# A transformer layer on eight cores: another order in the first stage, transposes by DMA in the last, and earlier sign loads

## The diff under test

Four things are changed together. In the first stage TensorE and ScalarE follow one list in which the transposes of tile t+1 stand ahead of V of tile t; VectorE takes V out of PSUM four tiles later in its program where it was two; the bf16 tile has four buffers for two, and the transposed blocks have four PSUM banks for two. The loads of weights wait for the constants and for certain tiles of x. In the last stage TensorE's transposes of z and of the third norm's output, and ScalarE's copies of them, are replaced by transposing DMAs on SyncE's queue; `zT` has two buffers, `ln3T` has one. The sign loads are issued by GpSimd, one per step from step 28 of head 14, where SyncE issued all 16 at the start of head 15; VectorE scales one chunk per step from step 22 of head 15, where it was every second step from step 7.

```diff
-    ln1bf = [R2[:, 16384 + i * DM:16384 + (i + 1) * DM] for i in range(2)]
+    ln1bf = [R2[:, b:b + DM] for b in (16384, 18432, 28672, 30720)]
...
+    ta = [t.bitcast(BF16) for t in (zb[0], zb[1], zb[2], sc[2])]
...
-    stage_a = []
-    for t in range(15):
-        stage_a.append(("V", t))
+    order_a = [("T", 0)]
+    for t in range(14):
+        order_a += [("T", t + 1), ("V", t)]
         if t % 4 == 3:
-            stage_a += [("K", t // 4), ("Q", t // 4)]
-    stage_a += [("K", 3), ("Q", 3), ("V", 15)]
-    stage_a += [("NK", 0), ("NQ", 0)]
+            order_a.append(("K", t // 4))
+        if t % 4 == 0 and t > 0:
+            order_a.append(("Q", t // 4 - 1))
+    order_a += [("T", 15), ("K", 3), ("Q", 3), ("V", 14), ("V", 15)]
+    order_a += [("NK", 0), ("NQ", 0)]
+    stage_a = [key for key in order_a if key[0] != "T"]
...
             for half in range(2):
                 e.wait_ge(a_app, 2 * t + half + 1)
-                if t > 0:
-                    e.wait_ge(a_ev, 2 * (t - 1) + half + 1)
+                if t > 1:
+                    e.wait_ge(a_ev, 2 * (t - 2) + half + 1)
...
-                e.wait_ge(c_ze, 2 * i + 2)
+                e.wait_ge(s_zt[i % 2], 16 * (i // 2 + 1))
...
-                e.wait_ge(c_le, 2 * i + 2)
+                e.wait_ge(s_lt, 16 * (i + 1))
...
-            if t - 2 >= 0 and t - 2 < 14:
-                v_evac(0, t - 2, bank_a[("V", t - 2)])
+            if t >= 4:
+                v_evac(0, t - 4, bank_a[("V", t - 4)])
+        v_evac(0, 13, bank_a[("V", 13)])
+        square(0, 0)
         v_evac(0, 14, bank_a[("V", 14)])
-        square(0, 0)
...
-                if h == H - 1 and k >= 7 and k % 2 == 1 and (k - 7) // 2 < NCH:
-                    scale_sign((k - 7) // 2)
+                if h == H - 1 and 22 <= k < 22 + NCH:
+                    scale_sign(k - 22)
...
     def gpsimd(e):
+        e.wait_ge(s_const, 16 * 5)
+        e.wait_ge(s_x[0], 16)
         e.dma_start(wv0, wv_h.ap()[0]).then_inc(s_w0[2], 16)
+        e.wait_ge(s_x[1], 16)
         e.dma_start(wk0, wk_h.ap()[0]).then_inc(s_w0[0], 16)
         e.dma_start(wq0, wq_h.ap()[0]).then_inc(s_w0[1], 16)
+        e.wait_ge(s_x[3], 32)
         e.dma_start(wk1, wk_h.ap()[1]).then_inc(s_wk, 16)
         e.dma_start(wq1, wq_h.ap()[1]).then_inc(s_wq, 16)
+        e.wait_ge(s_x[2], 48)
         e.dma_start(wv1, wv_h.ap()[1]).then_inc(s_wv, 16)
...
+                c = n - (H - 2) * STEPS - 28
+                if 0 <= c < NCH:
+                    if c == 0:
+                        e.wait_ge(k_mm, 4 * H)
+                        e.wait_ge(q_mm, 4 * H)
+                        e.wait_ge(v_mm, 16 * NPAIR)
+                    e.dma_start(R1[:, c * DM:(c + 1) * DM], sg_h.ap()[c]).then_inc(s_bw[c // 4], 16)
...
-            else:
-                e.wait_ge(c_tz, 2 * i)
-            e.dma_start(zraw, zs_h.ap()[i * 128:(i + 1) * 128, :]).then_inc(s_zr, 16)
+            elif i >= 2:
+                e.wait_ge(p_mm, 4 * (i - 1))
+            e.dma_start_transpose(zT[i % 2].rearrange("p (h q) -> p h q", h=H),
+                                  zs_h.ap()[i * 128:(i + 1) * 128, :]).then_inc(s_zt[i % 2], 16)
+
+        def turn_ln3(i):
+            e.wait_ge(p_ln3, i + 1)
+            if i > 0:
+                e.wait_ge(o_mm, 4 * i)
+            e.dma_start_transpose(ln3T.rearrange("p (c q) -> p c q", c=NCH), ln3).then_inc(s_lt, 16)
...
-        for i in range(NT):
+        for i in range(NT + 1):
             if i + 2 < NT:
                 load_z(i + 2)
-            e.wait_ge(o_x3, i + 1)
-            e.dma_start(out_h.ap()[i * 128:(i + 1) * 128, :], s2[i % 2]).then_inc(s_out[i % 2], 16)
-            if i + 3 < NT:
-                load_x2(i + 3)
+            if i < NT:
+                turn_ln3(i)
+            if i > 0:
+                store_out(i - 1)
+                if i + 2 < NT:
+                    load_x2(i + 2)
```

More of the change, by code:

```diff
@@ L119, in build_program @@
     xin = [wsf[:, 0:2048], wsf[:, 2048:4096], wsf[:, 6144:8192]]
-    zraw, zT = WS[:, 8192:10240], WS[:, 10240:12288]
+    zT = [WS[:, 8192:10240], WS[:, 10240:12288]]
     s1 = wsf[:, 8192:10240]
@@ L153, in build_program @@
     sem = nc.alloc_semaphore
-    s_const, s_x = sem("const"), [sem(f"x{i}") for i in range(4)]
+    s_const, s_eye, s_x = sem("const"), sem("eye"), [sem(f"x{i}") for i in range(4)]
     s_w0 = [sem(f"w0{n}") for n in "kqv"]
@@ L161, in build_program @@
     s_bb = sem("bb")
-    s_zr, s_xc, s_out = sem("zr"), [sem(f"xc{i}") for i in range(3)], [sem("out0"), sem("out1")]
+    s_zt, s_lt = [sem("zt0"), sem("zt1")], sem("lt")
+    s_xc, s_out = [sem(f"xc{i}") for i in range(3)], [sem("out0"), sem("out1")]
     a_aggr, a_rstd, a_app, a_tr, a_ev = (sem(n) for n in ("a_aggr", "a_rstd", "a_app", "a_tr", "a_ev"))
@@ L168, in build_program @@
     f_abs, f_sgn, f_mul = sem("f_abs"), sem("f_sgn"), sem("f_mul")
-    c_tz, c_ze, c_tl, c_le = sem("c_tz"), sem("c_ze"), sem("c_tl"), sem("c_le")
     p_mm, p_ev, p_aggr, p_r2, p_x2, p_ag3, p_r3, p_ln3 = (
@@ L209, in transposes_a @@
                 e.wait_ge(a_app, 2 * t + half + 1)
-                if t > 0:
-                    e.wait_ge(a_ev, 2 * (t - 1) + half + 1)
+                if t > 1:
+                    e.wait_ge(a_ev, 2 * (t - 2) + half + 1)
                 for c in range(8):
                     cc = half * 8 + c
-                    ins = e.transpose(tb[half][:, c * 128:(c + 1) * 128],
-                                      ln1bf[t % 2][:, cc * 128:(cc + 1) * 128], eye[:])
+                    ins = e.transpose(ta[2 * (t % 2) + half][:, c * 128:(c + 1) * 128],
+                                      ln1bf[t % 4][:, cc * 128:(cc + 1) * 128], eye[:])
                 ins.then_inc(a_tr, 1)
@@ L298, in weigh @@
             ins.then_inc(t_av, 1)
[L300 to L305, removed]
+        e.wait_ge(s_eye, 16)
+        m = -1
+        for kind, i in order_a:
+            if kind == "T":
+                transposes_a(i)
+                continue
+            m += 1
             if m >= 4:
@@ L315, in tensor @@
                     e.wait_ge(s_w0[0], 16)
-                    e.wait_ge(s_w0[1], 16)
                 e.wait_ge(a_ev, 8 * i + 8)
+            if kind == "Q" and i == 0:
+                e.wait_ge(s_w0[1], 16)
             if kind == "NK":
+                if i == 0:
+                    e.wait_ge(s_const, 16 * 5)
                 e.wait_ge(k_sq, 1)
@@ L374, in proj @@
             for hh in range(H):
-                ins = e.matmul(ringC[s][:], zT[:, hh * 128:(hh + 1) * 128],
+                ins = e.matmul(ringC[s][:], zT[i % 2][:, hh * 128:(hh + 1) * 128],
                                R2[:, hh * DM + s * 512:hh * DM + (s + 1) * 512], start=(hh == 0), stop=(hh == H - 1))
@@ L390, in ffn @@
             ins.then_inc(o_mm, 1)
-        transpose_z(0)
         for i in range(NT + 1):
@@ L395, in tensor @@
                 for s in range(4):
[L396 to L399, removed]
                     proj(i, s)
[L401 to L404, removed]
             if i > 0:
                 for s in range(4):
-                    if s == 3 and i + 1 < NT:
-                        transpose_z(i + 1)
                     ffn(i - 1, s)
@@ L498, in vector @@
             e.memset(V2[i][:, :, :, 128:129], 1.0).then_inc(s_one, 1)
-        done = 0
-        for t in range(NT + 2):
+        for t in range(NT + 1):
             if t < NT:
@@ L510, in vector @@
                 e.wait_ge(a_rstd, u + 1)
-                if u >= 2:
-                    e.wait_ge(a_tr, 2 * (u - 2) + 2)
+                if u >= 4:
+                    e.wait_ge(a_tr, 2 * (u - 4) + 2)
                 for half in range(2):
-                    e.tensor_scalar(ln1bf[u % 2][:, half * 1024:(half + 1) * 1024],
+                    e.tensor_scalar(ln1bf[u % 4][:, half * 1024:(half + 1) * 1024],
                                     xa[u % 4][:, half * 1024:(half + 1) * 1024],
@@ L662, in exponential @@
                          scale=C_ATTN).then_inc(t_exp, 1)
[L664 to L672, removed]
+        e.wait_ge(s_const, 16 * 5)
+        for t in range(2):
+            e.wait_ge(a_aggr, t + 1)
+            rstd_of(t % 3).then_inc(a_rstd, 1)
+        for kind, u in order_a:
+            if kind == "T":
+                t = u + 2
+                if t < NT:
+                    e.wait_ge(a_aggr, t + 1)
+                    if t >= 3:
+                        e.wait_ge(a_app, 2 * (t - 3) + 2)
+                    rstd_of(t % 3).then_inc(a_rstd, 1)
                 for half in range(2):
@@ L675, in scalar @@
                     e.copy(lnT[:, half * 8:half * 8 + 8, u * 128:(u + 1) * 128],
[L676 to L681, removed]
+                           ta[2 * (u % 2) + half][:, 0:1024].rearrange("p (c q) -> p c q", c=8)).then_inc(a_ev, 1)
+            if kind == "K" or kind == "Q":
+                kq_evac(0, kind, u, bank_a[(kind, u)])
         bound(0)
@@ L696, in scalar @@
                     bound(h + 1)
```

(23 more changed lines are left out.)

## What the kernel has to compute

```python
h   = layernorm(x)                                  # mean and variance over 2048
q, k, v = h @ W_Q[n] + b_Q[n], ...                  # 16 heads, 2048 -> 128
s   = q @ k.T / sqrt(128); s = where(causal, s, -1e5)
z   = softmax(s) @ v
x1  = x + layernorm(sum_n z[n] @ W_O[n] + b_O)
bw  = where(w >= 0, 1, -1) * mean(abs(w), axis=1)   # weight by its signs
out = x1 + layernorm(layernorm(x1) @ bw.T + bias)
```

## Where the time went without the edit

| what | value |
|---|---|
| time, median of 3 runs (lowest to highest) | 1620.7 us (1619.92 to 1622.81) |
| time of the profiled execution | 1623.46 us |
| its span on the slowest core | 1621.9 us |
| TensorE matmul busy | 1459.2 us, 90% |
| VectorE busy, ScalarE busy | 678.3 us and 675.9 us, 42% each |
| chain that ended last: TensorE, DMA, VectorE | 88%, 4%, 3% |
| tile of z (512 KB) loaded from DRAM, issue to landing | 7.6 us median of 16 |
| other loads of 512 KB, issue to landing | 6.3 us (wk, median) to 19.7 us (wq0) |
| tile of x (1 MB) loaded in the first stage | 6.0 us median of 16 |

### Profiler output for the unedited kernel

The page is one execution under the profiler, slowest core; times in us unless marked ns, Lnnn a source line. Parts: engine busy times, 40 slices in busy tenths (PEclk is TensorE's granted clock), DMA queues, the critical chain, the costliest instruction groups (busy, mean ns, idle before and its releaser), DMA issues.

```text
span 1621.9 us, 28763 instructions; the slowest of 8 cores (1611.6 to 1621.9 us)
## 1 busy us (share of the span) xinstructions
PE 1459.2 (90%) x9864; PEld 852.3 (53%) x9864; DVE 678.3 (42%) x1346; ACT 675.9 (42%) x1089; POOL 223.3 (14%) x334
## 2 busy tenths in 40 slices
PE   0566799999999999999999999955999999999994
PEld 0444456665665665666566566433444444444441
DVE  1545322444543544442122222133656556556562
ACT  0222355555555555555555555552333323323231
POOL 0000001102101111110110221121021111211212
PEclk9777999999999999999999999976999999999997
DMA  9432112343424424521321676165022131231311
GB/s 200 132 120 78 53 24 59 56 112 102 87 77 117 92 66 108 105 49 22 53 37 21 104 115 98 27 202 152 14 106 90 66 130 66 80 115 66 114 43 52
DMA packets 60427, 138.36 MB, mean 85 GB/s; under 512 B 37376, under 2 KB 38528, under 8 KB 51072
## 3 DMA queue, kind: packets, MB, share of 16 engines
q1 hardware_dynamic: 51936, 101.91, 19.4%
q0 software_dynamic: 8352, 34.61, 13.5%
HBM read 137.55 MB, written 33.55 MB: 105 GB/s over the span
## 4 chain that ended last, share of the span: by engine, by line
PE 88%; DMA 4%; DVE 3%; issue 2%; SPq 1%; ACT 1%; DVEq 1%; POOLq 0%; POOL 0%; ACTq 0%
PE fb L223 27%; PE fb L230 13%; PE zb L295 7%; PE sc L277 7%; PE sc L375 7%; PE sc L388 7%; PE fb L388 7%; PE fb L375 7%; DMA r<-x 2%; PE zb L214 2%; PE sc L230 1%; DVE st L414 1%; DMA zs<-ws 1%; PE zb L350 1%; SPq L822 1%
## 5 line engine op out<-in xcount | busy, mean ns | idle before, releaser
L661 ACT ACTIVATE ws<-sc,mneg 128x512 bf16<-128x512 f32 (+3 forms) x640 | 392.3, 624 | 418.8 <-PE sc L277 415.8
L223 PE MATMUL fb<-r,ws 128*128 128x512 bf16 x1920 | 477.0, 379 | 1.5
L223 PEld LDWEIGHTS fb<-r,ws 128*128 128x128 bf16 x1920 | 184.9, 98 | 173.5 <-issue 5.4
L295 PE MATMUL zb<-ws 128*128 128x129 bf16 x2176 | 232.6, 223 | 20.8 <-DVE ws L463 16.7
L760 POOL TENSOR_TENSOR ws<-ws,tri_sb 128x128 bf16<-128x128 bf16 x256 | 118.1, 465 | 956.0 <-ACT ws L661 955.3
L295 PEld LDWEIGHTS zb<-ws 128*128 128x128 bf16 x2176 | 174.1, 99 | 118.5 <-issue 33.6
L230 PE MATMUL fb<-ws,r 128*128 128x256 bf16 x1792 | 229.6, 273 | 3.5 <-DVE ws L424 3.5
L277 PE MATMUL sc<-ws 128*128 128x512 bf16 (+3 forms) x640 | 225.4, 354 | 3.9 <-ACT ws L661 2.5
L230 PEld LDWEIGHTS fb<-ws,r 128*128 128x128 bf16 x1792 | 173.9, 98 | 43.5 <-issue 7.0
L459 DVE RECIPROCAL rz<-zb 128x2 f32<-128x2 f32 x128 | 21.8, 170 | 338.6 <-PE zb L295 338.6
L628 ACT ACTIVATE rstd<-mv,small_sb 128x1 f32<-128x1 f32 x64 | 18.8, 294 | 281.2 <-DVE mv L416 150.6
(11 more groups left out here) (81 smaller groups left out, 1227.4 us busy)
## 6 DMA issues: line engine op xcount, KB each, us to landing
r<-x SPq DMA_DIRECT2D x16, 1024.0 KB, 6.0
r<-fwt SPq DMA_DIRECT2D x16, 1024.0 KB, 8.4
ws<-x SPq DMA_DIRECT2D x16, 1024.0 KB, 6.9
out<-ws SPq DMA_DIRECT2D x16, 1024.0 KB, 4.7
zs<-ws SPq DMA_DIRECT2D x64, 128.0 KB, 2.9
sg<-r SPq DMA_DIRECT2D x16, 512.0 KB, 4.4
r<-wo POOLq DMA_DIRECT2D x16, 512.0 KB, 13.0
r<-sg SPq DMA_DIRECT2D x16, 512.0 KB, 13.2
```

The costliest lines, as they stand in the source:

```text
L223: ins = e.matmul(bank[:], w[:, c * 128:(c + 1) * 128], lnT[:, c, i * 512:(i + 1) * 512], start=(c == 0), stop=(c == NCH - 1))
L295: ins = e.matmul(zb[u % 3][:, (r % 2) * VW:(r % 2) * VW + 129], P[n % NPT][:, r * 128:(r + 1) * 128], V2[(h // 2) % 2][:, j, h % 2, 0:129] ...
L661: e.activation(P[n % NPT][:, c0:512], sc[n % 3][:, c0:512], AF.Exp, bias=mneg[h % 2][:, 0:1], scale=C_ATTN).then_inc(t_exp, 1)
```

## Forecast, written ahead of the run

VectorE was to set the first stage's pace once TensorE left its loop, with TensorE full in the last stage. Terms: 76 + 28 - 5 + 2 = 101 us less, giving 1520 us, range 1503 to 1575.

## Timing with the edit

Change in run time: -5.5%.

The changed kernel takes 1532.4 us in the median and the kernel before 1620.7 us: 88.3 us less, a ratio of 0.9451 with a 95% interval of [0.9432, 0.9469]. Some executions on this chip were disturbed on half of the cores; medians here leave them out.

A forecast was written before the change was run, and what follows sets the result against it.

The forecast's parts named there:

- the loop between VectorE and TensorE in the first stage: First stage: VectorE's next statistics wait behind V, formed after fresh transposes; later eviction and added buffers make it 4.6 us a tile.
- a granted clock of 0.67 in the loop: First stage, 100 to 120 us before the change: TensorE at 0.67 of its clock, VectorE busy 9.21 of 20 us.
- The size of the first stage: First stage: exponentials start near 121 us instead of 197, 76 us less.
- that premise: First stage: x no longer shares the DMA engines with weights; 20 MB at 231 GB/s need some 90 us.
- The tail behind it: End of the first stage: some 20 us from the tiles' end near 101 us to the first exponentials near 121.
- The last stage: Last stage, TensorE full: without 32 transposes a tile gives back 1.8 us, 28 us in all.
- The strongest way to a slower kernel: Last stage: turning DMAs of 19.7 us, two on one queue, 39.4 us a tile for 29.4; 1705 us, slower at 0.11.
- the 5 us that were put down: Last stage: first and last tiles lie open to the third norm's turning DMA, 5 us back.
- The sign part: End of the heads: early sign loads remove VectorE's 8.4 us store wait, bunched scaling delays last z some 5; 2 remain.

## Afterwards

### Why the prediction was right

1520 us were predicted, in a range of 1503 to 1575 us, and 1532.4 us were measured, 88.3 us less than before where 101 were forecast. The terms, one by one:

- **The main cause is the loop between VectorE and TensorE in the first stage, as forecast.** In the kernel before, VectorE took V of a tile out of PSUM right after it had written the next tile. On TensorE that V stood behind the transposes of the next tile. So VectorE's next statistics waited for V, V for fresh transposes, and these for VectorE: it waited 70.9 us for V in this stage, and 7.6 us after the change. With the whole change but this one place put back, the kernel took 1574.5 us, 42.1 us more, and a tile cost 7.8 to 9.8 us; in the changed kernel it costs 4.82 us while x is there. The forecast was 4.6 us, some 5.5 with everything around it. It named the buffers beside the later place; what they add was not measured.
- **TensorE's clock is a part of the loop and not its cause.** The forecast had seen a granted clock of 0.67 in the loop. With the one place put back, a tile took 7.8 us in a stretch where the clock was 0.99 and up to 9.8 us in one where it was 0.75.
- **The weights behind x are the smaller half of the first stage.** With that alone on the kernel before 23 us were gained (1600.0 us); with that alone taken out of the change only 9.7 us were lost (1542.1 us), because VectorE then wrote a tile every 4.6 us behind the late start, where with x and weights in the new order it took 5.9 us, waits for x among them. The two together brought the first exponential from 197.4 to 128.9 us.
- **The size of the first stage was off: 76 us were forecast and 68.5 came on the slowest cores (66.8 to 75.3 on the eight).** I let the sixteen tiles go at some 5.5 us each from 13 us on, because x would no longer share the DMA engines with the weights, and the 20 MB of both would need some 90 us in all. The step that failed is that premise: the totals were weighed and not the order of arrival. The weights came beside x, a tile of x landed in 10.3 us in the median where before it was 6.0, and VectorE waited 22.2 us for x between tiles, most of it in stretches where the DMA engines were busy for 98% and more of the time. The first tile was written from 16.1 us on and the last was done at 105.7 us, where I had 13 and 101. The tail behind it was 23.2 us for my 20: TensorE, which had fallen behind, still had the last K, Q and two V to form. A reading was wrong as well, without harm to the sum: the tile of x that came to VectorE at 39 us in the kernel before was the second; the first was taken at 7.0 us.
- **The last stage gave 26.1 us where 28 were forecast.** The 512 transposes left TensorE, and the tile of the third norm that a DMA turns in their place, 4.3 us from issue to landing in the median, fits into the proj of some 14 us that it has: TensorE waits for it only for the first tile (2.62 us) and the last (4.73 us). The forecast took a turning DMA to be near a plain load, 7.6 us; the medians were 4.3 and 6.1. The strongest way to a slower kernel, two turning DMAs of 19.7 us in every tile, did not occur. The transposing DMAs alone on the kernel before gained 23 us (1600.2 us).
- **The open place was the seam, and the 5 us that were put down were about right by luck.** They were meant for the first and the last tile of the third norm. The waits there, 2.62 and 4.73 us, are inside the 26.1. A cost for which the forecast had no term came at the first tile of z: 15.30 us from issue to landing beside 1 MB of bias rows, 6.2 us more from the last z to the first projection. With the bias rows and the loads behind that tile held back it landed in 6.45 us and the kernel took 1525.8 us.
- **The sign part was forecast at 2 us and is worth nothing that can be measured:** alone on the kernel before it took 0.9995 [0.9982, 1.0007] of the time. Both effects came, with other sizes: the wait of VectorE for a store did not go but shrank from 8.44 to 6.01 us, and the last z came 7.8 us late behind the bunched scaling, for 5 forecast. The steps of the heads became 8.7 us shorter, and the two cancel.

So 101 us were forecast, and the spans of the two profiled executions differ by 90.6: 7.5 us are missing in the first stage, and 3.1 us in the seam and the last stage together, which gave 26.1 - 6.2 = 19.9 us for the 28 - 5 = 23 forecast; the 2.2 us of the heads for 2 forecast are within the spread of the cores.

### What to carry to other kernels

Where an in-order engine feeds another and takes its result back, the place of the take-back in the program sets the pace: put it so many turns later that the result is always there, before anything else is tuned (here two turns later made 42.1 us; the buffers were given with it, and what they add was not measured). What an early load brings depends on that: as long as the loop is slow it only shifts the start, and with a fast loop the order of arrival becomes the limit. A transposing DMA is worth its place on a path with a slot of known length; at a seam, where nothing hides it, count what else is being loaded at that moment, and on which queue.

### What the runs showed of the hardware that was not expected

- A transposing DMA of 128 x 2048 bf16 took 4.3 us from issue to landing out of SBUF and 6.1 us out of DRAM (medians of 16), while the plain load of the same tile took 7.6 us. The Trainium skill, page "Advanced Engine Details and Errata", section "X-Bar Transpose (TRN2)", says that transposing DMAs are as fast as regular ones; the trace agrees in these medians, with 6.1 beside 7.6 us, and not at the seam, where the first turned tile took 15.30 us beside the bias rows and the plain load of the kernel before, with the same loads issued behind it but through before their first packet, 5.82.
- It is made of small packets: those under 512 B rose from 37376 to 103680, (103680 - 37376) / 32 = 2072 for each of the 32 DMAs; with the transposing DMAs alone on the kernel before the count was 103680 as well. Its instruction held SyncE's queue for 3.8 us in the median for z, where the plain load's took 0.88 us, and for 13.80 us where it stood behind the first one at the seam.
- The loads that slowed the first turned tile stood on another queue, the bias rows on GpSimd's. The Trainium skill, page "DMA: Bandwidth & Descriptors", section "Issuing engines are not separate DMA queues", says that DMAs issued by the different engines run on the same 16 DMA engines and interleave. The trace agrees: in 5 us in which both were under way the two queues moved 256 packets of 4 KB and 268 small ones, so the turned tile got 0.07 MB and the bias rows 0.98; held back, they let it land in 6.45 us for 15.30. A store of z of 128 KB, 2.0 us in the median, took 11.2 us on the chain while GpSimd's sign loads were under way; from 1001 to 1011 us those moved 948 packets and 3.46 MB, SyncE's queue 584 packets and 0.15 MB.
- The granted clock was lower where TensorE stopped for each tile: the stretch from 100 to 120 us of the kernel before, with TensorE busy for 10.90 us, stood at 0.67, part of it at the lower of the two levels (1.2 and 2.4 GHz). In the changed kernel the stretch from 80 to 100 us, with TensorE busy for 18.19 us, stood at 1.00, but that from 40 to 60 us, busy for 15.95 us, at 0.76. VectorE's pace did not follow: it was 4.82 us a tile there as well.
